# Attention products with the reciprocals on VectorE in the first and last round, operands of the last round loaded chunk by chunk, new order tables

**Profiler page.** One profiled execution on the slowest core, in us unless ns is written; L12 is line 12 of the kernel. 1 busy time (PEld: TensorE's weight loads), 2 busy tenths in 40 slices (PEclk: granted clock), 3 DMA queues, 4 the chain that ended last, 5 costly groups with the idle time before them and its releaser, 6 DMA issues. The chain is left out here.

```text
span 2149.9 us, 44431 instructions
## 1 busy us (share of the span) xinstructions
PE 2042.5 (95%) x17512; PEld 1245.6 (58%) x17512; DVE 1631.8 (76%) x3050; ACT 1542.3 (72%) x3258; POOL 740.6 (34%) x718
## 2 busy tenths in 40 slices
PE   6937799999999999999999999999999999899997
PEld 3524366656565666566655655566656665577454
DVE  5445687787887788777877787878877787666997
ACT  3403477878887887887887778788788788675764
POOL 3057152224231342142321423044214232244766
PEclk9965899999999999999999999999999999999999
DMA  5793320013211331132211321133113311300434
GB/s 178 270 147 24 51 52 18 13 30 53 41 32 42 58 53 37 36 59 48 47 36 33 53 42 50 34 48 53 37 36 59 53 42 36 100 21 16 123 121 152
DMA packets 108721, 130.92 MB, mean 61 GB/s; under 512 B 41106, under 2 KB 84628, under 8 KB 106980
## 3 DMA queue, kind: packets, MB, share of 16 engines
q1 hardware_dynamic: 99428, 108.90, 22.3%
q0 software_dynamic: 9088, 19.22, 3.7%
HBM read 83.97 MB, written 43.59 MB: 59 GB/s over the span
## 5 line engine op out<-in xcount | busy, mean ns | idle before, releaser
L1253 DVE TENSOR_REDUCE part<-bank 128x1 f32<-128x512 f32 (+3 forms) x2304 | 1354.6, 640 | 393.9 <-PE bank L978 298.6
L832 ACT ACTIVATE zone<-bank 128x512 f32<-128x512 f32 (+3 forms) x2304 | 1155.8, 570 | 454.0 <-PE bank L999 283.3
L978 PE MATMUL bank<-k_op,q_op 48*128 48x512 f32 (+3 forms) x2304 | 834.4, 491 | 22.9 <-DMA k_op<-qk_d 15.9
L999 PE MATMUL bank<-q_op,k_op 50*128 50x512 f32 (+3 forms) x2304 | 814.2, 476 | 35.2 <-DMA q_op<-rows 32.6
L1029 PE MATMUL bank<-zone,v_op 128*17 128x512 f32 (+3 forms) x4608 | 572.5, 569 | 3.6 <-ACT zone L832 3.4
L999 PEld LDWEIGHTS bank<-q_op,k_op 50*128 50x128 f32 x2304 | 351.9, 188 | 278.5 <-issue 110.1
L978 PEld LDWEIGHTS bank<-k_op,q_op 48*128 48x128 f32 x2304 | 357.2, 190 | 211.4 <-issue 104.4
L727 POOL TENSOR_TENSOR tanh<-tanh,zone 128x512 f32<-128x512 f32 x160 | 205.2, 1282 | 695.0 <-ACT tanh L853 694.6
L1082 PE MATMUL bank<-slab_xt,w_sb 64*128 64x256 f32 x2560 | 399.7, 382 | 0.1
L1096 PE MATMUL bank<-w_sb,zone 64*128 64x256 f32 x2560 | 386.2, 381 | 3.1 <-DVE part L1253 2.5
L1096 PEld LDWEIGHTS bank<-w_sb,zone 64*128 64x128 f32 x2560 | 286.6, 187 | 35.0 <-issue 9.7
(11 more groups left out here) (126 smaller groups left out, 1246.3 us busy)
## 6 DMA issues: line engine op xcount, KB each, us to landing
qk_d<-zone SPq DMA_DIRECT2D x16, 1024.0 KB, 5.4
q_op<-qk_d SPq DMA_DIRECT2D x48, 256.0 KB, 6.1
k_op<-qk_d SPq DMA_DIRECT2D x48, 256.0 KB, 6.3
y_d<-y_sb SPq DMA_DIRECT2D x40, 256.0 KB, 2.0
w_sb<-in_w SPq DMA_DIRECT2D x32, 256.0 KB
w_sb<-in_w SPq DMA_DIRECT2D x8, 1024.0 KB
zone<-in_x SPq DMA_DIRECT2D x8, 512.0 KB, 8.2
xn_d<-zone SPq DMA_DIRECT2D x8, 512.0 KB, 8.7
```

Of the source, the lines that this page charges most:

```text
L832: s.activation(prob[:, k % P_SLOTS, off:], bank[plan.bank[x]][:, 0:CH - off], ACT.Exp).then_inc(s_done, 1)
L978: last = t.matmul(o[:, 0:w], q_[own, i * P:(i + 1) * P], km[own, j * CH:j * CH + w], start=True, stop=True)
L999: last = t.matmul(o[:, 0:CH - off], k_[own, b * P:(b + 1) * P], q[own, c * CH + off:(c + 1) * CH], start=True, stop=True)
L1253: v.tensor_reduce(part[:, h, i, j:j + 1], bank[plan.bank[x]][:, 0:w], AX.X, ALU.max).then_inc(m_free, 1)
```

**Starting point.**

| what | us |
|---|---|
| time, median of 3 runs (2153.18 to 2154.7) | 2153.63 |
| the profiled execution: its time | 2151.6 |
| its span | 2149.9 |
| TensorE busy (share) | 2042.5 (95%) |
| VectorE busy | 1631.8 (76%) |
| ScalarE busy | 1542.3 (72%) |
| GpSimd busy | 740.6 (34%) |
| TensorE's waits between 470 and 1840 us, all named | 3.6 |
| TensorE's granted clock, mean | 0.97 |

**Task.**

```python
xn = layernorm(x)                                    # x: (1, 4096, 256)
q, k, v = split(xn @ in_proj_weight.T)               # 16 heads of 16
p = softmax(q @ k.T / 4 + causal_mask)
attn = (p @ v) @ out_proj_weight.T
gates, idx = top_k(softmax(xn @ wg), 2)              # 8 experts
disp = tokens scattered to (8, 1280, 256) by expert and place
y = silu(disp @ fc1_w.T + fc1_b) @ fc2_w + fc2_b     # hidden width 1024
res = xn + sum(gates * y[pos])
out = x + attn + layernorm(res) * gamma + beta
```

**Modification.** In the first and last round VectorE, which already takes the sums and reciprocals, also multiplies them (so far it did this in the last round alone, GpSimd in all others); the middle rounds keep the product on GpSimd. The operands of the last round (`bao`, the earlier rounds' results) are no longer loaded by six transfers on one semaphore at the start of that round: every chunk has a buffer and a semaphore of its own, chunks 0 and 1 are loaded late in the round before, the others from the last round's O steps on. One buffer lies where the expert rows of group 3 are gathered, two where those of 6 and 7 are, so these gathers wait for the turns of chunks 1, 3 and 5; before, group 6 waited for that of chunk 3. The weights of the projection and gamma are loaded at the O step of chunk 1. All three order tables are new; they hold the same steps with the same multiplicities.

```diff
--- before.py
+++ after.py
@@ -64,52 +64,52 @@
 
 
 FIRST_ORDER = (
-    "M0M1M2M3M4M5M6M0M1R2M3M4M5M6M0M1M2M3M4M5M6S0M1S2M3S4S5M6S1M0M2R3M4M6S5M1M0M2VM3S5M4S6M5M1VM0M6S2M3M4S5S1M0M6M2"
...
+    "M0M1M2M3M4M5M6M0M1M2M3M4R5M6M0M1M2M3M4M5M6M0M1M2M3M4S5S6S0R1M2M3S5S6M4M0M1M5M2M6S3M4M0M1VS3M5M2S6M3S4M6VM0S1S5"
...
 )
 ORDER = (
-    "S3S1M0M6S2S5M4F3M1S0M2S6M5VM4S1S2M3S0M5M6VM1M2S4F03S5M6FS1M4FS2M5FS6M1FS4M2FS5M6FM1M4FM2M5VGS6S1M4S2M5S0VO6VG"
...
+    "S1S2S6M5M4S3M0F1S5M2M6VM4S3S0M2F61M5S4S3FM0S2M4FM5M3M0S4VFS2S5FM4S3FM0S2FS5M4FM3GM0GVS2M5M4M3VM0S6S5M4S3S1O2M0"
...
 )
 LAST_ORDER = (
-    "M0S1M2S3M4S5S6F0M1M3M2S5M4VS6S1M3F20FS5S4S6FFS1FS3FM5M4VFS6FM1M3F54FGS6FFM1S3FFGM2M6M3FS1FF2O0M6M1VVGF30M2M6FG"
...
+    "S0M1M2S3S4S5M6F1M0S3M2M4M6VS5S0M2F41S3S6S5FM0M2VFS3S6M0M5FFS2M3FS0S6FM5FM2F30M6FGFFM5FM2GFS6FFM4M5M1M2GF6O4GVV"
...
 )
 
 
@@ -343,7 +343,7 @@
 
 
 
-        bao = [rows_g[:, 6 + i // 2, i % 2] for i in range(4)] + 2 * [
+        bao = [rows_g[:, 3, 0], rows_g[:, 3, 1], rows_g[:, 6, 0], rows_g[:, 6, 1], rows_g[:, 7, 0], rows_g[:, 7, 1]] + [
             w2_sb[0][:, i * BT:(i + 1) * BT, :] for i in range(2)]
         bx, baot = ([view(a + i * BT * D, BT * D).rearrange("p (j d) -> p j d", j=BT) for i in range(2)]
                     for a in (12288, 14336))
@@ -379,7 +379,7 @@
         x_act, g_act, f_dve, gated, y_half = sem("x_act"), sem("g_act"), sem("f_dve"), sem("gated"), sem("y_half")
         y_store = [sem(f"y_store{i}") for i in range(2)]
         xb_load, xb_done, xb_store, late_dma = (sem(n) for n in ("xb_load", "xb_done", "xb_store", "late_dma"))
-        ao_load, b_load = [sem(f"ao_load{i}") for i in range(3)], [sem(f"b_load{i}") for i in range(2)]
+        ao_load, b_load = [sem(f"ao_load{i}") for i in range(NC)], [sem(f"b_load{i}") for i in range(2)]
         b_gather, b_xn = [sem(f"b_gather{i}") for i in range(NB)], [sem(f"b_xn{i}") for i in range(2)]
         b_res, b_norm, b_scaled, b_beta, b_rstd, b_turn, b_aot, b_proj, b_out, b_store = (
             sem(n) for n in ("b_res", "b_norm", "b_scaled", "b_beta", "b_rstd", "b_turn", "b_aot", "b_proj", "b_out", "b_store"))
@@ -401,9 +401,6 @@
             return (k, phase) if 0 < r < ROUNDS - 1 and k < NT // 2 else (k, None)
 
 
-        def ao_loaded(c):
-            return (ao_load[0], 16 * 6) if c < 6 else (ao_load[c - 5], 16)
-
         def chunks(engine, begin, rest, between=None):
 
             begin(0, 0)
@@ -477,23 +474,26 @@
             def load_xn(i):
                 sp.dma_start(bxn[i % 2], xn_t[:, i * BT:(i + 1) * BT, :]).then_inc(b_xn[i % 2], 16)
 
+
             def load_ao(c):
                 done = 2 * DH * (ROUNDS - 1)
-                sp.dma_start(bao[c][:, :, 0:done], ao_t[:, c * BT:(c + 1) * BT, 0:done]).then_inc(ao_loaded(c)[0], 16)
+                sp.wait_ge(ao_store[c % 2], 16 * ((ROUNDS - 2) * (NC // 2) + c // 2 + 2))
+                sp.dma_start(bao[c][:, :, 0:done], ao_t[:, c * BT:(c + 1) * BT, 0:done]).then_inc(ao_load[c], 16)
 
             def load_x_beta(i):
                 sp.dma_start(bx[i % 2], xb_t[:, i * BT:(i + 1) * BT, :]).then_inc(b_load[i % 2], 16)
 
-            def begin_last():
-                sp.wait_ge(pv_done, P_SLOTS // GROUP + (ROUNDS - 1) * N_V)
-                sp.dma_start(wo_sb, wo.rearrange("(c p) f -> p c f", p=P)).then_inc(late_dma, 16)
-                sp.dma_start(gam, gamma.rearrange("(a d) -> a d", a=1).broadcast_to([P, D])).then_inc(late_dma, 16)
-                for i in range(2):
-                    load_xn(i)
-                for i in range(2):
-                    sp.wait_ge(ao_store[i], 16 * ((ROUNDS - 1) * NC // 2 + 1))
-                for c in range(6):
-                    load_ao(c)
+
+            def load_late(c):
+                if c + 2 < NC:
+                    load_ao(c + 2)
+                if c == 0:
+                    load_xn(0)
+                if c == 1:
+                    load_xn(1)
+                    sp.wait_ge(pv_done, P_SLOTS // GROUP + (ROUNDS - 1) * N_V)
+                    sp.dma_start(wo_sb, wo.rearrange("(c p) f -> p c f", p=P)).then_inc(late_dma, 16)
+                    sp.dma_start(gam, gamma.rearrange("(a d) -> a d", a=1).broadcast_to([P, D])).then_inc(late_dma, 16)
 
             def sp_round(r, plan):
                 half, par = divmod(r, 2)
@@ -505,8 +505,6 @@
                     sp.wait_ge(s_ready, r * N_S)
                     sp.wait_ge(f_ready, r * N_F)
                     sp.wait_ge(f_dve, r * SLABS)
-                if last:
-                    begin_last()
                 for x in plan.steps:
                     if x[0] == "T":
                         i = x[1]
@@ -516,9 +514,6 @@
                         if i >= 2:
                             sp.wait_ge(b_beta, i - 1)
                             load_x_beta(i)
-                    elif x[0] == "B" and x[1] in (4, 5):
-                        sp.wait_ge(b_turn, x[1] + 1)
-                        load_ao(x[1] + 2)
                     elif x[0] == "C":
                         i = x[1]
                         sp.wait_ge(b_out, i + 1)
@@ -532,8 +527,13 @@
                                 sp.dma_start(q_op[(par + x[2]) % 2][row:row + 1, c * CH:(c + 1) * CH].bitcast(F32)
                                              .rearrange("o (t q) -> o t q", t=TPC),
                                              rows[a:a + TPC, c % 2, s, :].bitcast(F32)).then_inc(row_dma[c % 2], 16)
-                    elif x[0] == "O" and not last:
+                    elif x[0] == "O" and last:
+                        load_late(x[1])
+                    elif x[0] == "O":
                         c = x[1]
+                        if r == ROUNDS - 2 and c >= NC - 2:
+                            sp.wait_ge(v_ready, ROUNDS)
+                            load_ao(c - NC + 2)
                         k, phase = beta_step(r, c)
                         if phase == 0:
                             if k:
@@ -698,7 +698,7 @@
                 if plan is not LAST:
                     v_operand(r + 1, 1 - par)
                 for x in plan.steps:
-                    if x[0] == "O" and plan is not LAST:
+                    if x[0] == "O" and plan is PLAN:
                         c = x[1]
                         b = c % 2
                         wait(rden_done, 2 * (r * NC + c) + 2)
@@ -769,8 +769,9 @@
 
             for i in range(NB + 1):
                 if i < NB:
-                    if i == 6:
-                        wait(b_turn, 4)
+
+                    if i in (3, 6, 7):
+                        wait(b_turn, {3: 2, 6: 4, 7: 6}[i])
                     pool_gather(i)
                 if i >= 2:
                     for k in (i - 2,) if i < NB else range(NB - 2, NB):
@@ -1271,18 +1272,23 @@
                         b = c % 2
                         o = bank[plan.bank[x]][:, :].rearrange("p (j s w) -> p j w s", s=2, w=VW)[:, :, 0:OW, :]
                         outputs.reach(2 + r * NC + c + 1)
-                        o_outs.reach(r * NC + c - 1)
+                        o_outs.reach(r * NC + c - (plan is PLAN))
                         v.tensor_reduce(o_sum[:, b].rearrange("p j h w -> p (j h) w"), o, AX.X, ALU.add).then_inc(rden_done, 1)
                         rdens.reach(2 * (r * NC + c) + 1)
                         v.reciprocal(rden[:, b], o_sum[:, b, :, :, DH]).then_inc(rden_done, 1)
 
 
+                        if plan is PLAN:
+                            continue
+                        rdens.reach(2 * (r * NC + c) + 2)
                         if plan is LAST:
-                            rdens.reach(2 * (r * NC + c) + 2)
-                            dve.wait_ge(*ao_loaded(c))
-                            v.tensor_tensor(bao[c][:, :, (ROUNDS - 1) * 2 * DH:].rearrange("p j (h d) -> p j h d", h=2),
-                                            o_sum[:, b, :, :, 0:DH], rden[:, b].unsqueeze(3).broadcast_to([P, TPC, 2, DH]),
-                                            ALU.mult).then_inc(o_out, 1)
+                            dve.wait_ge(ao_load[c], 16)
+                            to = bao[c][:, :, (ROUNDS - 1) * 2 * DH:]
+                        else:
+                            ao_stores[b].reach(16 * (c // 2 + 1))
+                            to = ao_sb[:, b]
+                        v.tensor_tensor(to.rearrange("p j (h d) -> p j h d", h=2), o_sum[:, b, :, :, 0:DH],
+                                        rden[:, b].unsqueeze(3).broadcast_to([P, TPC, 2, DH]), ALU.mult).then_inc(o_out, 1)
                     elif kind == "T":
                         group_residual(x[1], x[1] // 2, x[1] % 2)
                     elif kind == "U":
@@ -1313,6 +1319,7 @@
             pieces = Waits(dve, m_free)
             highs = Waits(dve, row_high)
             o_outs = Waits(dve, o_out)
+            ao_stores = [Waits(dve, ao_store[i]) for i in range(2)]
             dve.wait_ge(part_zero, 1)
             turned_rows = Waits(dve, row_done)
             row_loads = [Waits(dve, row_dma[i]) for i in range(2)]
```

(47 more changed lines are left out.)

**After the run.** The edit saved 0.78% of the run time.

The kernel takes 2137.16 us (median of 6 runs, 2130.67 to 2141.13) against 2153.4 us for the kernel before on the same chip: ratio 0.9922, 95% interval [0.9907, 0.9937], about 16 us less. The profiled run took 2138.2 us, its span is 2136.5 us.

What follows compares the result with a forecast made beforehand. TensorE was taken to bound the kernel, with only the two ends having time to give. Sum: 8 + 2 + 5.6 + 1.5 = about 17 us, from 2153.6 to about 2137 us, range 2124 to 2149.

Steps and rivals of the forecast that it cites:

- First round: First round: with the product on VectorE, operand rows no longer queue behind SyncE's store; 8 us of wait, 2 us of clock.
- Middle rounds: Middle rounds: can change only by how well the new order packs the same products; no gain counted.
- its way to the slower side: Six middle rounds: new order overlaps fewer half-height products, losing some 1.5%, 21 us, giving 2158 us; slower by over 0.2%: 0.09.
- Last round: Last round: chunk 0 loaded a round earlier ends TensorE's wait for a bank, 5.6 us, plus 1.5 us of clock.
- The clock's share of 1.5 us: Last round: 1.5 us gained from TensorE's clock, which was 0.93 in that window.
- The end: End of kernel: TensorE's 6.8 us wait for the last product stays, as the new table ends almost alike; nothing counted.
- The two new waits of gathers: Gathers of groups 3 and 7: their added waits should be met in time; no cost counted.

**Why the prediction came out, and where its steps did not.**

The forecast was 2137 us, 2124 to 2149, and 2137.16 was measured. Two of its steps were wrong, in opposite directions, and that they nearly cancelled is luck. The main cause of the 16 us gained is that SyncE no longer waits, in the first round, for a product that GpSimd made late; that is worth 15 to 21 us, and the new order of the middle rounds takes some 9 us of it back.

**First round: the main cause, right in kind, mis-sized.** The forecast put 10 us on the first round: SyncE waits for GpSimd's late product before its store, operand rows for TensorE queue behind it, 8 us of wait and 2 us of clock. The mechanism is shown by two runs. The changed kernel with the product back on GpSimd took 2168.7 us, and TensorE stood still for 35.0 us until rows came that SyncE issued at 229.2 us, right behind that store. The same kernel with only the store issued one O step later took 2138.2 us, though GpSimd's product was as late as before (228.2 us). With the product on VectorE as the only gain left (old tables, loads at the last round's start) the kernel took 2132.9 us, ratio 0.9903 [0.9882, 0.9924]: 21 us, 16 to 25 by the interval. By the traces the first round's last sums came 15.4 us earlier in that kernel, and 17.2 us earlier with the new loads too. So the term was too small, mostly in the clock. With the old tables all of the 10.4 us wait went, not 8 us of it. And before, TensorE was granted 1.00 at 220 to 230 us, and after the wait 0.50 until 250 us, so that 13.0 us of work ran at about half rate. That is some 6.5 us, not 2; without the wait the clock stayed at 1.00. The Trainium skill, "TensorE: Matmul & The Clock Gate", section "HAM oscillation — how this bites in real kernels", describes such a gap: the engine waits for data, falls to the lower clock, and the work after the wait starts slow; the trace agrees, with 1.00 ahead of the wait and 0.50 after it.

**Middle rounds: wrong.** The forecast said that they change only by how well the new order packs the products, and counted nothing. All rounds there grew from 231.7 to 233.3 us, 9 us in six. With the old middle table alone put back the kernel took 2128.3 us and a round 231.8 us, so the table is the cause. The forecast had this as its way to the slower side, at 1.5% of a round; it came with 0.7%.

**Last round: about right by the traces, too small to show in the times.** The forecast took 7.1 us: VectorE's idle time until the operands had landed, TensorE's wait of 5.6 us that came of it, and 1.5 us of clock. That wait is gone. TensorE stood idle for 15.8 us of the last round before, and for 8.9 in the changed kernel. In the four other kernels with the new loads it was 8.6 to 9.0 us; with the loads put back to the round's start it was 16.9 us with the old tables and 12.1 with the new ones. So the loads save some 7 to 8 us of waiting with the old tables, but only 3 us with the new ones, where TensorE, even with the loads at the round's start, waits only 3.7 us for the maxima that VectorE makes late. The changed kernel's last round got 5.8 us shorter in its profile, where TensorE was granted 0.64 and 0.85 in the twenty microseconds from 1960 on, some 5 us by these clocks (an estimate); the kernel with the old middle table, with the same last table and loads, ran that round at 1.00 in 270.9 us instead of 275.8. The times do not resolve the loads: put back to the round's start they gave 2135.7 us against 2137.2, and with the old tables 2132.9 against 2125.3, with overlapping intervals. The clock's share of 1.5 us was not separated.

**The end: right.** It was counted as nothing. TensorE still waits 6.9 us (6.8 before) for VectorE's last product, and the stretch from the last sums to the end went from 16.7 to 17.8 us. The two new waits of gathers show in no wait of TensorE.

**What the sum hides.** Code alone, with all old tables, took 2125.3 us, ratio 0.9883 [0.9853, 0.9912]. By the ratios the new tables cost about 8 us of that (0.9922 - 0.9883 of 2153), with intervals that just overlap; the traces put it in the middle rounds, 1.5 us in each. The lowest median of the kernels run here is that of the new code with the old tables; the changed kernel with only the middle table put back (2128.3 us) cannot be told from it.

**What to carry to other kernels.**

An engine that issues transfers in a fixed walk passes on every wait that it takes: look not only for who needs the waited-for result, but for which transfers stand behind it, and either make the result early or put the wait later in the walk; here one step later was worth 30 us (2168.7 to 2138.2). A wait of TensorE costs more than its own length where the clock falls after it, so price both from the rows around it. When a change bundles code with a newly searched order, run the code with the old order and each order by itself: a total that meets the forecast can hide a loss of 9 us.

**What was not expected of the hardware.**

The product on VectorE is not always short. Two of the changed kernel's last products, and GpSimd's operation at that time:

```profile
2102.42 0.29 DVE L1290 TENSOR_TENSOR w_sb<-o_sum,rden 128x128 f32<-128x128 f32 x1
...
2119.39 1.47 DVE L1290 TENSOR_TENSOR w_sb<-o_sum,rden 128x128 f32<-128x128 f32 x1
...
2118.82 1.89 POOL L764 TENSOR_TENSOR keep<-keep,b_dev 128x1024 f32<-128x1024 f32 x1
```

The same operation takes 0.29 us, or 1.47 us where GpSimd's operation on 128x1024 began first; it ends at 2120.86 us, 0.15 us after GpSimd's (2120.71). Of the sixteen such products in this trace five took 0.94 us or more; each began while a GpSimd product on 128x512 or 128x1024 was under way, and ended 0.14 to 0.16 us after it. The Trainium skill, "SBUF — State Buffer", section "SBUF: two separate sides", says that VectorE and GpSimd share a pair of ports which one of them holds for a whole instruction, also where VectorE reads two operands from SBUF against a GpSimd operation that reads it. These five agree; the first row above does not show it, as it began within a GpSimd operation on 128x4 (2101.94 us, 1.04 us long) and still took 0.29 us. No run here took the overlap away. The slow last product stands on the path that sets the end, where TensorE waits 6.9 us; the kernel before has one of 1.47 us in the same place, so the change did not bring it.

The clock also fell where TensorE was not idle: in the profile of the changed kernel it was busy for 49.49 of the 50 us from 1950 to 2000 us, at a clock of 0.90, and for 9.77 of the 10 us from 1960 on, at 0.64. Runs of that one kernel lie 10 us apart (2130.67 at a mean clock of 0.981, 2141.13 at 0.974). Why is open.
